# Two more warming products ahead of the first transposition of x

## The chip, the cores and the metric

The kernel runs on the eight cores of one Trainium2 chip, one launch, one batch element to a core; no core reads another's data. The metric is device time in microseconds (us), that of the slowest core. A core has TensorE (PE: matrix products; PEld is its weight load), VectorE (DVE), ScalarE (ACT), GpSimd (POOL) and SyncE (SP, which issues most loads).

## What is computed

Two attention layers over x (8 x 112 x 256) and a context y (8 x 375 x 256), all in float32. The first has 16 heads of 16 and adds three branches:

```python
x = _layernorm(tgt, ln1_g, ln1_b)
q, k, v = (_heads(t) for t in jnp.split(x @ sa_wqkv, 3, axis=-1))
wei = softmax(where(causal & not padded, einsum('bhtd,bhsd->bhts', q, k) * scale, -inf))
result = tgt + _merge(einsum('bhts,bhsd->bhtd', wei, v)) @ sa_wproj + sa_bproj
xq, xs = _layernorm(result, ln2_g, ln2_b), _layernorm(src, ln2_g, ln2_b)
# cross attention of 16 heads: q2 = xq @ ed_wq; k2, v2 = split(xs @ ed_wkv)
result = result + _merge(softmax(q2 k2^T * scale) v2) @ ed_wproj + ed_bproj
h = relu(_layernorm(tgt, ln3_g, ln3_b) @ ff_w1 + ff_b1)
result = result + h @ ff_w2 + ff_b2
```

The second has one head, q1 of that result, k1 and v1 of the raw context, a mask over the keys, and adds its input: `out = softmax(where(mask == 0, -1e9, q1 k1^T)) v1 + result`.

## The kernel before

Every core keeps all weights and its own x and y in SBUF. The PSUM is used as eight banks of 512 columns. Each engine's work is written as a list of steps (PE_ORDER, ACT_ORDER, DVE_ORDER), and an engine takes its list strictly in order; nothing schedules at run time. Steps are tied by semaphores: a step of TensorE that fills a bank tells the engine that empties it, and a step that reuses a bank waits until its last tile is emptied. `@b` in PE_ORDER is the bank.

The head of PE_ORDER is what matters here. A step `warm n k @b` (L704) issues n products of the all-zero tile `warm` (128 x 128, against 128 x 512 columns, bf16) into bank b, with nobody reading the result; k only tells the steps apart. `sa_hide r @b` (L733) is one product of the same size, which zeroes a bank that later takes the scores. VectorE sets `warm` to zero first, and TensorE waits for that once (`warm_set`), ahead of its first step. `cols` (L709) transposes the 28 rows of gains and biases. `x_T 1` and `x_T 0` (L717) transpose the two halves of xhat, x after its first normalization; both wait for `xhat_set`. xhat comes from the load of x, statistics on VectorE (L467, L471, L474), the reciprocal root on GpSimd (L311) and one VectorE step (L490). `pad` (L713) is a product of one row for the padding mask. Then `sa_hide 0`, the four steps of k and q (L723, sixteen products of 112 columns in float32), and `sa_s` (L744, the 32 small products of the first scores). ScalarE and VectorE empty x_T into x1T (L355, L478), which k and q read.

TensorE waits for a bank in a `warm` step only if a tile was emptied from that bank earlier in the list:

```python
if kind == "warm":
    b = int(step.partition("@")[2])
    if BEFORE[step]:
        pe.wait_ge(emptied[b], BEFORE[step])
    for _ in range(n):
        mm(banks[:, b, :], warm[:, 0:P], warm[:, :], start=True, stop=True)
```

Of the kernel before, what the change touches and what calls it, by code (L numbers as in the profile page):

```python
# [38 lines left out]
def steps(text):  # L39
# [5 lines left out]

PE_ORDER = steps("""
    warm 1 2 @0, sa_hide 2 @1, warm 1 4 @2, warm 1 1 @3, warm 1 6 @4, warm 1 5 @5, sa_hide 1 @6, cols @7,
    sa_hide 3 @0, warm 1 3 @2, x_T 1 @3, x_T 0 @4, pad @5, sa_hide 0 @2, k 0 @7, k 1 @3, q 0 @4, q 1 @5, sa_s,
    y_raw 0 @7, y_raw 1 @4, v @5, k1 1 @3, k1 0 @7, sa_t 3 @4, sa_t 1 @0, sa_t 0 @6, ffn_up 5 @2, ffn_up 4 @5,
    ffn_up 0 @1, sa_t 2 @6, y_T 0 @4, ffn_up 2 @3, sa_R 0 @0, sa_pv 0 @2, sa_pv 2 @1, sa_pv 1, sa_pv 3, ffn_up 3 @6,  # L50
    sa_R 1 @0, ffn_up 1 @2, y_T 1 @3, sa_half @0, sa_proj, ffn_up 7 @1, k2 0 @4, k2 1 @3, ln2_T 0 @6, ln2_T 1 @0,
# [925 lines left out]
```

## Time and profile before

| what | us |
|---|---|
| median of three runs (57.8 to 57.9) | 57.8 |
| the profiled execution's own time | 58.01 |
| its span, first to last instruction, on core 5, the slowest | 56.21 |
| spans of all eight cores | 54.2 to 56.2 |
| busy on core 5: TensorE, weight load, VectorE, ScalarE, GpSimd | 52.1, 38.6, 37.2, 28.8, 10.7 |

The page shows one execution on its slowest core. The trace holds all eight cores, and each can be asked for its timeline. The times in a timeline count from the first instruction of that core. A product's busy time is modelled at its end, so of products that follow each other the distance of their starts is the better measure. The page's clock line gives the granted clock of TensorE in tenths of full speed; TensorE has two levels, 1.2 and 2.4 GHz.

### The profile page before, as it was taken

The numbers are of one execution on the slowest core, as the hardware profiler recorded it, in microseconds if no ns is written. First come the engines' busy times: TensorE is split into PE (matmuls) and PEld (weight loads), VectorE is DVE, ScalarE is ACT, GpSimd is POOL, SyncE is SP. The second block draws the span as 40 slices with busy tenths as digits, with TensorE's granted clock in tenths as the row PEclk, the third lists the DMA queues.
The fourth block names the chain that finished last, engine by engine and source line by source line (L and its number), as shares of the span: only waits on it lengthen the run. The fifth ranks groups of instructions, "written<-read, shape, count | busy, mean of one in ns | idle before, by whom it ended". The sixth has DMA issues, their size and how long they took to land.

```text
span 56.2 us, 1379 instructions; the slowest of 8 cores (54.2 to 56.2 us)
## 1 busy us (share of the span) xinstructions
PE 52.1 (93%) x447; PEld 38.6 (69%) x447; DVE 37.2 (66%) x109; ACT 28.8 (51%) x86; POOL 10.7 (19%) x30
## 2 busy tenths in 40 slices
PE   1999999999999999999999999999999999999830
PEld 0322399885589889767857575569998899585710
DVE  1037862999998764846999898979694333279230
ACT  0820391149968814304537998899999120007200
POOL 4934000028992060068000000000000000000000
PEclk9999999999999999999999999999999999999999
DMA  0498999989996899910000000000000000000011
GB/s 0 137 147 187 294 298 334 344 258 322 299 206 41 206 405 424 281 34 0 0 12 0 6 0 0 0 0 0 0 0 12 0 0 0 0 12 0 0 40 41
DMA packets 2690, 6.10 MB, mean 108 GB/s; under 512 B 320, under 2 KB 1020, under 8 KB 2428
## 3 DMA queue, kind: packets, MB, share of 16 engines
q1 hardware_dynamic: 2640, 6.00, 38.9%
q8 instruction: 4, 0.07, 0.5%
q10 hardware_dynamic: 44, 0.01, 0.1%
q14 instruction: 2, 0.02, 0.1%
HBM read 5.90 MB, written 0.11 MB: 107 GB/s over the span
## 4 chain that ended last, share of the span: by engine, by line
PE 85%; DMA 5%; DVE 3%; POOL 1%; issue 1%; ACT 1%
PE banks L686 18%; PE banks L691 11%; PE banks L864 8%; PE banks L842 6%; PE banks L855 6%; PE banks L723 6%; DMA x_in<-x 5%; PE banks L874 4%; PE banks L923 3%; PE banks L755 3%; PE banks L900 3%; PE banks L792 2%; PE banks L744 2%; PE banks L885 2%; PE banks L765 2%; PE banks L780 2%
## 5 line engine op out<-in xcount | busy, mean ns | idle before, releaser
L422 ACT ACTIVATE prob<-banks,mx_x 112x375 f32<-112x375 f32 x16 | 9.0, 572 | 1.6 <-DVE mx_x L611 1.4
L611 DVE TENSOR_REDUCE mx_x<-banks 112x1 f32<-112x375 f32 x16 | 7.8, 542 | 0.9 <-PE banks L855 0.8
L864 PEld LDWEIGHTS banks<-identf,prob 112*128 112x128 f32 x48 | 4.8, 140 | 0.8 <-ACT prob L422 0.5
L864 PE MATMUL banks<-identf,prob 112*128 112x112 f32 x48 | 5.3, 260 | 0.0
L686 PEld LDWEIGHTS banks<-x3T,w_sb 128*128 128x128 f32 x32 | 4.1, 191 | 0.8 <-ACT prob L422 0.5
L686 PE MATMUL banks<-x3T,w_sb 128*128 128x112 f32 x32 | 4.6, 280 | 0.0
L311 POOL TENSOR_TENSOR rstd<-veps,half 112x1 f32<-112x1 f32 (+1 forms) x3 | 2.0, 670 | 12.0 <-DVE veps L474 12.0
L704 PE MATMUL banks<-warm 128*128 128x512 bf16 x6 | 3.2, 630 | 1.2 <-DVE warm L480 1.2
L842 PE MATMUL banks<-w_sb,hT 128*112 128x256 f32 x16 | 4.0, 385 | 0.0
L330 POOL TENSOR_SCALAR yhat<-y_in,rstd,shift 128x256 f32<-128x256 f32 x3 | 3.6, 1223 | 0.1
L855 PE MATMUL banks<-k2T,qT_x 32*112 32x375 f32 x32 | 3.6, 518 | 0.0
L448 ACT ACTIVATE l1p<-banks,l1neg 112x256 f32<-112x256 f32 (+1 forms) x2 | 0.8, 415 | 5.0 <-DVE l1neg L632 5.0
L842 PEld LDWEIGHTS banks<-w_sb,hT 128*112 128x112 f32 x16 | 2.6, 177 | 0.9 <-issue 0.5
L422 ACT ACTIVATION_READ_ACCUMULATOR prob<-banks,mx_x 112x1 f32 x16 | 3.2, 202 | 0.0
L425 ACT COPY prob2T<-banks 128x448 f32<-128x448 f32 x7 | 3.2, 559 | 0.0
L691 PE MATMUL banks<-wkv_sb,xsT 128*128 128x256 f32 x12 | 3.2, 386 | 0.0
L691 PE MATMUL banks<-wvT_sb,yT_sb 128*128 128x256 f32 x12 | 2.9, 381 | 0.0
L587 DVE COPY prob2T<-banks 128x448 f32<-128x448 f32 x5 | 2.9, 617 | 0.0
L686 PE MATMUL banks<-yT_sb,wkT_sb 128*128 128x375 f32 x8 | 2.8, 487 | 0.0
L686 PE MATMUL banks<-xsT,wkv_sb 128*128 128x375 f32 x8 | 2.7, 480 | 0.0
L874 PE MATMUL banks<-prob2T,v2z 128*32 128x112 f32 x96 | 2.5, 260 | 0.0
L733 PE MATMUL banks<-warm 128*128 128x512 bf16 x4 | 2.5, 620 | 0.0
(146 smaller groups left out, 103.6 us busy)
## 6 DMA issues: line engine op xcount, KB each, us to landing
w_sb<-w SPq DMA_DIRECT2D x2, 1024.0 KB, 13.2
wq_sb<-wq SPq DMA_DIRECT2D x3, 256.0 KB, 10.4
wproj_sb<-wproj SPq DMA_DIRECT2D x2, 256.0 KB, 11.8
wkv_sb<-wkv SPq DMA_DIRECT2D x1, 512.0 KB, 11.0
y_in<-y SPq DMA_DIRECT2D x1, 384.0 KB, 5.8
wk_sb<-wk SPq DMA_DIRECT2D x1, 256.0 KB, 3.9
wv_sb<-wv SPq DMA_DIRECT2D x1, 256.0 KB, 6.2
wkT_sb<-wkT SPq DMA_DIRECT2D x1, 256.0 KB, 6.9
```

Of the source, the lines that this page charges most:

```text
L330: pool.tensor_scalar(yhat[:, j, :], y_in[:, j, :], rstd[:, 2 + j:3 + j], shift[:, j:j + 1], ALU.mult, ALU.subtract).then_inc(yhat_set, 1)
L422: act.activation(prob2[:, h, 0:J], tile(t)[0:T, 0:J], ACT.Exp, bias=mx["x"][:, h:h + 1], accum_out=sums["x"][:, h:h + 1]).then_inc(emptied ...
L425: act.copy(prob2T[:, n, r, :, :], tile(s)[:, 0:NR * T].rearrange("p (q t) -> p q t", q=NR))\
L611: dve.tensor_reduce(mx["x"][:, h:h + 1], tile(f"x_s {n} {r}")[0:T, 0:J], AX.X, ALU.max, negate=True)\
L686: last = mm(t, wt[:, c, c0:c0 + P], rhs[:, c, :], start=(c == 0), stop=(c == CC - 1))
L691: last = mm(t, src[c], wt[:, c, c0:c0 + width], start=(c == 0), stop=(c == CC - 1))
L704: mm(banks[:, b, :], warm[:, 0:P], warm[:, :], start=True, stop=True)
L723: last = mm(t[:, 0:T], (wk if kind == "k" else wq)[:, c, P * n:P * n + P], x1T[:, c, :], start=(c == 0), stop=(c == CC - 1))
L842: last = mm(of_bank("ffn_d 0")[0:T, 0:C], hT[:, n, :], w2[:, n, :], start=(n == 0), stop=(n == FC - 1))
L855: mm(of_bank(s)[0:T, 0:J], qT["x"][rows_r, c, :], k2T[rows_r, b, c, :], start=True, stop=True)\
L864: last = tr(t[:, T * i:T * i + T], prob2[:, h, P * r:P * r + P], identf[0:T, 0:T])
L874: last = mm(t[W * i:W * i + W, 0:T], v2z[:, r, b, P * c + W * i:P * c + W * i + W], prob2T[:, n, r, i, :], start=(b == r == 0), stop=(b == ...
```

## The change

Two steps of one product each are put into PE_ORDER after `warm 1 3 @2` and ahead of `x_T 1`, on the same bank 2:

```diff
-    sa_hide 3 @0, warm 1 3 @2, x_T 1 @3, x_T 0 @4, pad @5, sa_hide 0 @2, k 0 @7, k 1 @3, q 0 @4, q 1 @5, sa_s,
+    sa_hide 3 @0, warm 1 3 @2, warm 1 7 @2, warm 1 8 @2, x_T 1 @3, x_T 0 @4, pad @5, sa_hide 0 @2, k 0 @7, k 1 @3, q 0 @4, q 1 @5, sa_s,
```

On TensorE, between the transposition of the gains and biases (cols_in) and that of x (xhat), the order of the program differs in one row:

```order
 L709 MATMUL banks<-identf,cols_in 128x28
 L733 MATMUL banks<-warm 128x512
-L704 MATMUL banks<-warm 128x512
+L704 MATMUL banks<-warm 128x512 x3
 L717 MATMUL banks<-identf,xhat 128x112 x2
 L713 MATMUL banks<-padb,onesb 112x112
```

One warming product has become three; what stands before and behind is the same, and so are the lists of all other engines.

## Rows read from the trace of the kernel before

**Rows 1.** List of cores: span and mean granted TensorE clock of each

```profile
core 0: 54.6 us, clock 1.000
...
core 3: 54.2 us, clock 1.000
core 4: 56.0 us, clock 1.000
core 5: 56.2 us, clock 1.000
core 6: 54.5 us, clock 0.999
```

**Rows 2.** Page, core 5: clock in 40 slices; shares of the chain by engine

```profile
PEclk9999999999999999999999999999999999999999
...
PE 85%; DMA 5%; DVE 3%; POOL 1%; issue 1%; ACT 1%
```

**Rows 3.** Chain of waits, core 5, head: start us, us, what

```profile
5.26 0.42 DVE xhat L490
...
7.17 3.29 PE banks L723 x16
```

**Rows 4.** Timeline of TensorE, core 5: start, us, line, out<-in, count [idle before]

```profile
2.02 1.91 PE L704 MATMUL banks<-warm 128*128 128x512 bf16 x4
...
4.93 0.63 PE L704 MATMUL banks<-warm 128*128 128x512 bf16 x1
5.73 0.63 PE L717 MATMUL banks<-identf,xhat 112*128 112x112 f32 x2 [0.17 <-DVE xhat L490]
...
7.06 2.02 PE L723 MATMUL banks<-x1T,wk_sb 128*128 128x112 f32 x8
...
10.50 1.05 PE L744 MATMUL banks<-kT_sa,qT_sa 32*112 32x112 f32 x32
```

**Rows 5.** Timeline of TensorE, core 4

```profile
4.53 0.61 PE L733 MATMUL banks<-warm 128*128 128x512 bf16 x1
4.92 0.63 PE L704 MATMUL banks<-warm 128*128 128x512 bf16 x1
5.35 0.58 PE L717 MATMUL banks<-identf,xhat 112*128 112x112 f32 x2
5.86 0.34 PE L713 MATMUL banks<-padb,onesb 1*112 1x112 bf16 x1
6.13 0.61 PE L733 MATMUL banks<-warm 128*128 128x512 bf16 x1
6.62 2.02 PE L723 MATMUL banks<-x1T,wk_sb 128*128 128x112 f32 x8
...
10.27 1.08 PE L744 MATMUL banks<-kT_sa,qT_sa 32*112 32x112 f32 x32
```

**Rows 6.** Timeline of TensorE, core 6

```profile
5.87 0.34 PE L713 MATMUL banks<-padb,onesb 1*112 1x112 bf16 x1
...
6.63 1.12 PE L723 MATMUL banks<-x1T,wk_sb 128*128 128x112 f32 x8
...
8.76 1.05 PE L744 MATMUL banks<-kT_sa,qT_sa 32*112 32x112 f32 x32
```

**Rows 7.** Timeline of TensorE, core 7

```profile
4.42 0.39 PE L733 MATMUL banks<-warm 128*128 128x512 bf16 x1
4.64 0.38 PE L704 MATMUL banks<-warm 128*128 128x512 bf16 x1
5.48 0.41 PE L717 MATMUL banks<-identf,xhat 112*128 112x112 f32 x2 [0.45 <-DVE xhat L490]
```

**Rows 8.** Timeline of TensorE, core 3

```profile
4.93 0.45 PE L704 MATMUL banks<-warm 128*128 128x512 bf16 x1
5.21 0.36 PE L717 MATMUL banks<-identf,xhat 112*128 112x112 f32 x2
...
8.39 1.05 PE L744 MATMUL banks<-kT_sa,qT_sa 32*112 32x112 f32 x32
```

## The prediction

> **What bounds the kernel now.** I read the list of cores first, because the time is that of the slowest of eight cores that run one program on data of one shape. Six cores end at 54.2 to 54.6 us; cores 4 and 5 end at 56.0 and 56.2 [rows 1]. So 1.6 us and more of the time belong to two cores alone, and a step that helps or hurts only the other six moves the time by nothing until they pass these two. The profiled execution took 58.01 us with a span of 56.21 on core 5, so 1.80 us lie around the span. The three runs shown have a median of 57.8; less 1.80 that is a span of 56.0, which is core 4's. Core 5 had its x later than core 4. I take core 4 for the typical late core and make the sum against both.
>
> Then the chain of waits on core 5: after the load of x come xhat, the two transpositions of x (L717), the products of k and q (L723) and the scores (L744) [rows 3, 4], and from there to the end nearly every piece is TensorE's; the chain gives it 85% of the span [rows 2]. TensorE is the bound, and what it loses at the head should arrive at the end.
>
> That it does arrive is read from the timeline of several cores. From the first score (L744) to the end of the span core 3 has 54.2 - 8.39 = 45.8 us, core 6 has 54.5 - 8.76 = 45.7, core 4 has 56.0 - 10.27 = 45.7 and core 5 has 56.2 - 10.50 = 45.7 [rows 1, 4 to 6, 8]. The scores begin anywhere in a stretch of 2.1 us, and the rest takes the same time on each of them. No later wait, weight load or other engine takes up a delay or cuts a gain. **The span is the start of L744 plus 45.74 us**, and only the head has to be forecast.
>
> Where does the head of cores 4 and 5 lose its time? From the first product of k to the first score core 6 needs 8.76 - 6.63 = 2.13 us, core 4 needs 10.27 - 6.62 = 3.65 and core 5 needs 10.50 - 7.06 = 3.44 [rows 4 to 6]. The eight products of k take 1.12 us on core 6 and 2.02 us on cores 4 and 5: TensorE at the upper of its two levels (2.4 GHz) there, at the lower (1.2 GHz) here. The clock line of the page is no help, since it reads full speed through the whole span [rows 2]; the length of one form of product tells the level. A warming product (512 columns) starts (1.91 - 0.63)/3 = 0.43 us after the one before it on core 5 [rows 4], which is 1.2 GHz, and 4.64 - 4.42 = 0.22 us after it on core 7 [rows 7], which is 2.4 GHz. All cores begin at the lower level and leave it at different times: core 7 before 4.64, core 3 by its transpositions at 5.21 (0.36 us for both, against 0.58 on core 6), core 6 just after its last product of 0.61 us at 6.13, cores 4 and 5 not before the end of q, near 10 us (on core 5 the sixteen products of k and q take 3.29 us of the chain, 0.21 each, and k's eight alone 1.12 on core 6) [rows 3 to 8].
>
> What TensorE did before that is the clue. Core 4 and core 6 did the same work at the same time to within 0.01 us: transpositions at 5.35 and the last hiding product at 6.13 (core 6's rows of these two read as core 4's do, and are not repeated), the padding at 5.86 and 5.87, k at 6.62 and 6.63 [rows 5, 6]. One is at the upper level when k begins and the other is not. So this program stands at an edge, and a core on the wrong side of it pays 3.65 - 2.13 = 1.52 us. Core 5 is on the wrong side too, and did less: its xhat came late, and TensorE stood idle for 0.17 us before the transpositions at 5.73 [rows 4]. The stretch from the end of the last warming product to k is the thin one in all cores: two small transpositions, one product for the padding, one hiding product.
>
> **The change part by part.** It adds two products of 512 columns on bank 2, each with a weight load of its own, between the warming product at 4.92 and the transpositions. Nothing is removed and nothing changes place; ScalarE, VectorE, GpSimd and the DMA queue have the same rows. No wait comes with them: bank 2 has had no tile to be emptied yet, and the weights were set by 1.19. The next thing behind them on TensorE is the first transposition, which waits for xhat, and behind it are padding, the hiding product, k and q.
>
> The price of the two: 2 x 0.43 = 0.86 us at the lower level, 2 x 0.22 = 0.44 at the upper. What hides a part of it is the idle time of TensorE until xhat is there. On core 4 the transpositions follow the warming product without a gap (4.92 + 0.43 = 5.35 [rows 5]), so they move by the full 0.86, to 6.21. On core 5 they move from 5.73 to 4.93 + 0.43 + 0.86 = 6.22, by 0.49. On core 6 by 0.86 to 6.21. On core 7 the products end at 4.64 + 0.66 = 5.30, before its transpositions at 5.48, and cost nothing [rows 7]; on core 3 at most 0.44 us [rows 8]. Such cores stay near 54.6 and are out of the question.
>
> What the products may give: on core 4 and core 5 TensorE is then busy without a gap from 4.53 to 6.21 with products of full width, ahead of the thin stretch, where it had 0.82 us of them before. Core 6 crossed the edge with no more than it has today. I therefore expect every core to be at the upper level when k begins. The head after the transpositions is then core 6's: 8.76 - 5.35 = 3.41 us from the first transposition to the first score, which has the transpositions and the hiding product at the lower level, and k and q at the upper. Sum: 6.21 + 3.41 = 9.62, plus 45.74 is a span of **55.36**, plus 1.80 is **57.16 us**. Against the profiled 58.01 that is -0.85 (core 5: +0.49 for the later start, 3.41 in place of 10.50 - 5.73 = 4.77 for the rest, -1.36); against core 4's 57.8 it is -0.65 (+0.86, and 3.41 in place of 4.92, -1.51). Core 6 and those like it become 0.86 slower, and as slow as the late ones: the gain is what remains of 1.5 us when all cores pay 0.86.
>
> The bounds of this case: if the level rises while the second new product runs, that one takes 0.22 and the transpositions 0.36 instead of 0.58, together some 0.4 us less (56.8). If it rises one product of k late, or xhat comes later than 6.21, some 0.2 more (57.4).
>
> Of what such a late rise can cost, the trace says 1.52 us, 2.7% of the span, and the sum uses that. The Trainium skill ("TensorE: Matmul & The Clock Gate", Part 1) says that the ramp penalty is under 1% of a typical kernel span and that one should not fit to a count of cold products. By that page at most 0.56 us could be won, less than the 0.86 that two products cost, and the change would come out near +0.3; the cores of this trace differ by more than that, so the measurement decides, and the page's outcome is given a chance below.
>
> **The rivals.** *The late cores stay late.* The thin work is only moved to 6.21 to 7.5, and a core whose level would rise on what it does then may still miss it; cores 4 and 6 show how little separates the two. The mechanism is k and q at the lower level behind transpositions that start 0.86 later: k at 6.62 + 0.86 = 7.48, the scores 3.44 to 3.65 later at 10.9 to 11.1, a span of 56.7 to 56.9, and 58.5 us (to 58.7), slower by 0.7. It decides from the point where one of the eight cores still runs k at 0.23 us a product. Against it speaks that the two cores would have twice the wide products ahead of the thin stretch that core 6 had. 17 in 100.
>
> *The level rises in the middle.* k runs low and q high on the slowest core: 9.62 + 0.9 (2.02 less 1.12) = 10.5, a span of 56.3, 58.0 us: no change, to slightly slower. This would be near the outcome by the page's rule. 5 in 100.
>
> *No core is late even without the products.* Which cores are late is not set by the program, as cores 4 and 6 show, so an execution of the kernel before could have none; it would take 54.6 + 1.8 = 56.4, and the changed kernel, at 57.15 all the same, would be slower by 0.75. Against it: three runs between 57.8 and 57.9, and a profile at 58.0, all as long as a late core makes them. 5 in 100.
>
> *More is won.* Every core reaches the upper level before the second new product, and no start moves by more than 0.44: 54.6 to 54.9, 56.4 to 56.7 us. Core 6, at the lower level until past 6.13, speaks against it. 3 in 100.
>
> **How the numbers follow.** My forecast, 57.15 us, has 70 in 100, with a range of its own of 56.8 to 57.4. With the third rival, at the same time, it makes 75, and the second brings 80 up to 58.0. As the forecast's own bounds can be missed as well, the range goes on to the first rival's 58.5, and leaves out what is under 56.8. A measurement of this kernel tells about 0.2% (0.12 us) from no change. Faster: the forecast and the last rival, 0.73. Same: the second, 0.05. Slower: the first and the third, 0.22.
>
> **What would show it.** In the changed kernel's profile the eight spans should lie closer together, the slowest near 55.4, and more of them at it. On every core the eight products of k should take 1.12 us, none 2.02. On cores that are low until then the transpositions should start near 6.2 and L744 near 9.6; span less L744 should still be 45.7. A core with k at 2.02 and L744 past 10.5 shows the first rival; spans of 54.9 at most show the last one; a remainder other than 45.7 would mean that something behind the scores does take up time, and that the sum is wrong where I hold it safest.

## The result and the profile after

The changed kernel takes 57.14 us in the median of four runs (57.09 to 57.14), the kernel before 57.85 (57.8 to 58.01): a ratio of 0.987, with a 95% interval of 0.985 to 0.989. It is 1.3% faster. The profiled execution took 57.09 us with a span of 55.3 on the slowest core. One execution of the kernel before, of those run beside the experiments below, took 63.8 us with a granted clock of 0.85 to 0.96 on four of its cores, and is counted nowhere.

The list of cores of the changed kernel, which answers to [rows 1] (span, mean granted clock):

```profile
core 0: 54.4 us, clock 1.000
core 1: 55.3 us, clock 1.000
core 2: 54.7 us, clock 1.000
core 3: 55.2 us, clock 1.000
core 4: 54.9 us, clock 1.000
core 5: 55.3 us, clock 1.000
```

Nobody is at 56 any more, and three cores share the end. The timeline of TensorE on core 5, the slowest, answers to [rows 4] (start, us, line, tile, count):

```profile
4.92 1.49 PE L704 MATMUL banks<-warm 128*128 128x512 bf16 x3
6.20 0.55 PE L717 MATMUL banks<-identf,xhat 112*128 112x112 f32 x2
...
6.87 0.39 PE L733 MATMUL banks<-warm 128*128 128x512 bf16 x1
7.45 1.11 PE L723 MATMUL banks<-x1T,wk_sb 128*128 128x112 f32 x8 [0.19 <-ACT x1T L355]
...
9.57 1.05 PE L744 MATMUL banks<-kT_sa,qT_sa 32*112 32x112 f32 x32
```

The two new products are part of the first row: three products in 1.49 us, all at the lower level (0.43 us from start to start, 0.63 for the last). The transpositions start at 6.20 without idle time. Then the level rises: the hiding product at 6.87 takes 0.39 us, where the same product took 0.61 before [rows 5], and the eight products of k take 1.11, as on core 6 before [rows 6], not 2.02. From the first score to the end: 55.3 - 9.57 = 45.7 us.

Core 4 of the same execution gets the higher level a little earlier, in its second new product:

```profile
4.92 1.25 PE L704 MATMUL banks<-warm 128*128 128x512 bf16 x3
6.01 0.36 PE L717 MATMUL banks<-identf,xhat 112*128 112x112 f32 x2
...
9.19 1.05 PE L744 MATMUL banks<-kT_sa,qT_sa 32*112 32x112 f32 x32
```

and core 2 has it before the three warming products, which then take 0.81 us together:

```profile
4.65 0.81 PE L704 MATMUL banks<-warm 128*128 128x512 bf16 x3
5.29 0.36 PE L717 MATMUL banks<-identf,xhat 112*128 112x112 f32 x2
...
8.47 1.05 PE L744 MATMUL banks<-kT_sa,qT_sa 32*112 32x112 f32 x32
```

Seven of the eight cores end 45.7 us after their first score. Core 2 does not: 54.7 - 8.47 = 46.2 us. VectorE waits there for a sum on GpSimd (xb) that itself waits for the load of a bias (bproj):

```profile
21.26 0.42 DVE L599 TENSOR_TENSOR res<-banks,xb 112x256 f32<-112x256 f32 x1 [0.44 <-POOL xb L334]
```

The chain of waits of core 5 answers to [rows 3] (start, us, what), and below it the chain's shares from the page, to [rows 2]:

```profile
5.13 1.28 PE banks L704 x3
6.41 0.36 PE banks L717 x2
6.86 0.45 ACT x1T L355
...
7.45 2.01 PE banks L723 x16
```

```profile
PE 92%; issue 1%; DVE 1%; ACT 1%
```

The load of x and its statistics have left the chain. The head is now bound by the warming products themselves, and the sixteen products of k and q take 2.01 us of it in place of 3.29.

### The profile page after: what moved, and what is told of

It reads as the page before. It is cut to its first block, busy times and chain, and to the rows that moved or that the text cites. A ratio compares the mean times of both kernels' runs of the same rounds, so it can differ in the third digit from the quotient of the medians.

```text
span 55.3 us, 1383 instructions; the slowest of 8 cores (54.4 to 55.3 us)
## 1 busy us (share of the span) xinstructions
PE 51.2 (93%) x449; PEld 37.7 (68%) x449; DVE 37.1 (67%) x109; ACT 28.7 (52%) x86; POOL 10.7 (19%) x30
## 4 chain that ended last, share of the span: by engine, by line
PE 92%; issue 1%; DVE 1%; ACT 1%
PE banks L686 18%; PE banks L691 11%; PE banks L864 9%; PE banks L842 7%; PE banks L704 6%; PE banks L855 6%; PE banks L874 4%; PE banks L723 4%; PE banks L733 3%; PE banks L923 3%; PE banks L755 3%; PE banks L900 3%; PE banks L792 2%; PE banks L744 2%; PE banks L885 2%; PE banks L765 2%
## 5 line engine op out<-in xcount | busy, mean ns | idle before, releaser
L704 PE MATMUL banks<-warm 128*128 128x512 bf16 x8 | 4.0, 630 | 1.2 <-DVE warm L480 1.2
L704 PEld LDWEIGHTS banks<-warm 128*128 128x128 bf16 x8 | 1.1, 140 | 2.8 <-issue 1.7
```

## The experiments

A core is called late below when it runs k at the lower level. That can be read only in the one execution of each run that has a profile; of the others only the spans are known, and there a core counts as late by a span of 55.9 us or more (for e4_four, where all cores start later, see there). Which cores are late, and whether any is, differs from one execution to the next, and it belongs to the kernel; so all executions are counted, and for each kernel the count of those with a late core stands beside the time. For the kernel before, run beside the others, that makes 51 executions: 46 with at least one late core (57.7 to 59.6 us) and 5 without (56.5 to 56.7); in all 95 of 408 cores were late. Code and step lists are cut to the changed places; `...` stands for what is left out.

### Idle time in place of products

```diff
-    sa_hide 3 @0, warm 1 3 @2, x_T 1 @3, ...
+    sa_hide 3 @0, warm 1 3 @2, hold, x_T 1 @3, ...
...
+            act.wait_ge(held, 1)
+            act.copy(slack[:, :], warm[:, 0:448]).then_inc(free, 1)
...
+                    if s == "warm 1 3":
+                        last.then_inc(held, 1)
+                if kind == "hold":
+                    pe.wait_ge(free, 1)
```

> The kernel before, with TensorE held still between its last warming product and the first transposition of x for about as long as the two new products take: it waits there for one copy of 448 columns on ScalarE (about 0.6 us with the handing over), and computes nothing. Theory (the products are wide work that a core at the lower level lacks before the thin stretch): idle time gives nothing of it, so more cores than two begin k at the lower level. On those, transpositions near 6.2, the eight products of k in 2.0 us, scores at 10.6 to 11.1, time 58.2 to 58.7. Rival (it is enough that k begins 0.86 us later, whatever TensorE does until then): every core has k in 1.12 us, scores near 9.6, time 57.1 to 57.2.

Measured: 59.61 us (59.57 to 59.75, four executions), 1.027 of the kernel before (1.021 to 1.033), three or four late cores in each. TensorE on core 4 (in this kernel the lines stand 8 lower: L725 is x_T, L731 k and q, L752 the scores):

```profile
6.21 0.63 PE L725 MATMUL banks<-identf,xhat 112*128 112x112 f32 x2 [0.65 <-ACT slack L352]
...
7.54 2.02 PE L731 MATMUL banks<-x1T,wk_sb 128*128 128x112 f32 x8
...
11.19 1.85 PE L752 MATMUL banks<-kT_sa,qT_sa 32*112 32x112 f32 x32
```

The transpositions start when those of the changed kernel do, 6.21 against 6.20, and the time is worse by 2.5 us. A later start alone is not what helps, and the rival falls. The size was wrong, though: I expected 58.7 at most. The last row shows why. The level now rises so late that the 32 scores run at the lower level too, 1.85 us against 1.05, and the products behind them begin at 12.97.

### The same products behind the thin stretch

```diff
-    ... sa_hide 0 @2, k 0 @7, ...
+    ... sa_hide 0 @2, warm 1 7 @7, warm 1 8 @7, k 0 @7, ...
```

> The same two products of 512 columns, but behind the thin stretch, between the last hiding product and the first product of k, on bank 7. Theory (they have to stand ahead of the thin stretch and fill the wait for xhat): cores whose x comes in time begin k near 7.4 at the upper level and have scores near 9.6; a core whose xhat comes late still stands idle before the transpositions, may have k in 2.0 us and scores near 10.9 to 11.1, so the time is 57.1 where no such core is, and up to 58.6 where one is. Rival (only the number of products ahead of k counts): no core with k in 2.0 us in any execution, 57.1 to 57.2.

Measured: 58.71, 56.84, 58.67 and 58.67 us: three of four executions with late cores, three or four in each. In the profile cores 2, 3 and 5 are late; core 3 is the worst of them:

```profile
5.91 0.64 PE L717 MATMUL banks<-identf,xhat 112*128 112x112 f32 x2 [0.36 <-DVE xhat L490]
...
7.15 1.06 PE L704 MATMUL banks<-warm 128*128 128x512 bf16 x2
8.00 1.89 PE L723 MATMUL banks<-x1T,wk_sb 128*128 128x112 f32 x8
...
11.23 1.05 PE L744 MATMUL banks<-kT_sa,qT_sa 32*112 32x112 f32 x32
```

All three have their transpositions later than 5.35, the time at which the warming products end at the lower level (core 2 at 5.68, core 5 at 5.55), so TensorE waited for xhat there. The number of products ahead of k is that of the changed kernel; where they stand decides, and ahead of the transpositions they also fill that wait. The rival, that only the number counts, falls.

### One product, and four

```diff
-    ... warm 1 3 @2, x_T 1 @3, ...
+    ... warm 1 3 @2, warm 1 7 @2, x_T 1 @3, ...
```

> One new product in place of two, at the same place. By the sum each product costs 0.43 us on the slowest core while that core is at the lower level, so transpositions near 5.78, scores near 9.2, a span of 54.9 and 56.7 us, if one is enough to bring every core to the upper level before k. Theory: one is close to enough; if some core is still late, k takes 2.0 us there, scores come at 10.5 to 10.7 and the time is 58.0 to 58.3. Rival (two are needed): late cores in every execution, 58.0 to 58.3.

> The kernel with one new product once more, on the same chip as e9_one_bproj, with more executions. Theory (one product is close to the edge but mostly enough): 56.7 to 57.0, with at most a rare execution at 58 or more in which one core has k in 2.0 us. Rival (that four executions had no such core was luck): a third or more of the executions at 58 or more.

Measured: e3_one 56.77 us (56.71 to 56.95, four executions, no late core), 0.978 of the kernel before (0.973 to 0.983); e10_one_again 56.88 (six executions: 56.61, 56.72, 56.82, 56.94, and two with one late core, 58.27 and 58.51). Core 4 of e3_one:

```profile
4.92 1.06 PE L704 MATMUL banks<-warm 128*128 128x512 bf16 x2
5.78 0.58 PE L717 MATMUL banks<-identf,xhat 112*128 112x112 f32 x2
...
9.18 1.05 PE L744 MATMUL banks<-kT_sa,qT_sa 32*112 32x112 f32 x32
```

Transpositions at 5.78 and scores at 9.18 are the numbers of the sum. One product is enough most of the time and 0.4 us cheaper than two; the lateness does not vanish at one, it becomes rarer: 2 of these 10 executions against 46 of 51. On how rare, the expectation of e10_one_again was too hopeful: two in six, a third, is what it had called the rival.

```diff
-    ... warm 1 3 @2, x_T 1 @3, ...
+    ... warm 1 3 @2, warm 1 7 @2, warm 1 8 @2, warm 1 9 @2, warm 1 10 @2, x_T 1 @3, ...
```

> Four new products in place of two, at the same place: what one costs when the level is no longer in question. Theory: the third and fourth bring nothing and cost 0.22 to 0.43 us each on the slowest core, by whether that core has reached the upper level by then: transpositions near 6.6 to 7.06, scores near 10.0 to 10.3, time 57.5 to 57.9. Rival (more products bring the level earlier, or are hidden): 57.1 to 57.2, as with two.

Measured: 57.94 us (57.32 to 58.01, ten executions, no core with k in 2.0 us in the profile). Core 6, the slowest:

```profile
4.93 2.34 PE L704 MATMUL banks<-warm 128*128 128x512 bf16 x5
7.06 0.41 PE L717 MATMUL banks<-identf,xhat 112*128 112x112 f32 x2
...
10.29 1.05 PE L744 MATMUL banks<-kT_sa,qT_sa 32*112 32x112 f32 x32
```

Five products take 2.34 us, 0.43 each: on this core the level rises with the last of them. Two more than the change has cost 0.8 us and bring nothing, just above the top of what the theory gave (57.9). Lateness is out of the question: a late core would end at 7.06 + 4.77 + 45.7 = 57.5 us or later (4.77 from the transpositions to the scores, as on core 5 before [rows 4]), and no span is over 56.2. Of the 0.8 us some 0.7 stand ahead of the scores (10.29 against 9.57 to 9.60); behind them core 6 takes 56.2 - 10.29 = 45.9 us, 0.2 more than in the changed kernel, and where that comes from stays open.

### The order alone

```diff
-    ... warm 1 3 @2, x_T 1 @3, x_T 0 @4, pad @5, sa_hide 0 @2, k 0 @7, ...
+    ... warm 1 3 @2, sa_hide 0 @2, x_T 1 @3, x_T 0 @4, pad @5, k 0 @7, ...
```

> No new product: the last hiding product, which the program needs anyway, is moved ahead of the two transpositions, so that as many wide products stand in the head as before, one more of them ahead of the thin stretch and one less in it. Theory (what counts is how much wide work a core has done by the time k begins, and idle time and thin work are the lack of it): the order alone adds none, so there are still cores with k in 2.0 us in most executions; transpositions near 5.8, on late cores scores at 10.4 to 10.8, time 57.9 to 58.3. Rival (the order is what counts: the wide work has to stand ahead of the thin stretch): no late core, transpositions near 5.8, k near 6.9 to 7.0, scores near 9.1, time 56.7.

Measured: 56.69, 58.50, 59.44 and 56.79 us; two of four executions with late cores, one and two of them. Neither side wins. The order alone does not suffice. Without a late core the time is the rival's 56.7; whether late cores become rarer is not shown, since two of four executions against 46 of 51 can still be chance.

```diff
-    ... sa_hide 1 @6, cols @7, sa_hide 3 @0, warm 1 3 @2, x_T 1 @3, ...
+    ... sa_hide 1 @6, sa_hide 3 @0, warm 1 3 @2, cols @7, x_T 1 @3, ...
```

> No new product: only the small transposition of gains and biases moved behind the last warming product, so that the gap between two wide products is closed. Theory: cores whose xhat comes early enough have their transpositions near 5.25, k in 1.12 us and scores near 8.7; cores whose xhat comes later than that stand idle and some of them begin k at the lower level, scores near 10.3 to 10.6; time 56.3 to 56.6 in executions without such a core and 57.8 to 58.3 with one, so the median depends on how often xhat is late. Rival (the gap does not matter): late cores as often as in the kernel before, 57.8 to 58.3 in nearly every execution.

Measured: 58.19 us (ten executions: 56.66, 56.78 and 56.92 without a late core, 58.08 to 58.43 and once 60.39 with one). In the profile cores 4 and 5 are late. Core 5:

```profile
5.38 0.64 PE L717 MATMUL banks<-identf,xhat 112*128 112x112 f32 x2
...
6.71 2.02 PE L723 MATMUL banks<-x1T,wk_sb 128*128 128x112 f32 x8
...
10.37 1.13 PE L744 MATMUL banks<-kT_sa,qT_sa 32*112 32x112 f32 x32
```

Its transpositions were not held up at all, so my condition (late only where xhat is late) is wrong: closing the gap between two products is not enough even for a core with its x in time. Cores 0 and 1 of this profile did the same to within 0.01 us up to 6.22 and have k in 1.12. Seven of ten against 46 of 51 is too close to show that late cores become fewer.

The two together, one new product and the gap closed:

```diff
-    ... sa_hide 1 @6, cols @7, sa_hide 3 @0, warm 1 3 @2, x_T 1 @3, ...
+    ... sa_hide 1 @6, sa_hide 3 @0, warm 1 3 @2, warm 1 7 @2, cols @7, x_T 1 @3, ...
```

> One new product, and the small transposition of gains and biases (L709) moved behind the last warming product, so that the wide products follow each other without the 0.37 us that lie between two of them there. By the sum: the wide work ends near 5.44 on a core at the lower level, the small transposition takes some 0.22, the transpositions of x start at 5.66 to 5.7 in place of 5.78, scores near 9.1, a span of 54.8, time 56.6 to 56.7. Theory: no late core, since the gap that is closed was lack of wide work too. Rival (VectorE now copies gains and biases later and holds up x1T, so that k starts as late as with one product at the old place or later): 56.8 to 57.0.

Measured: 57.00 us (56.97 to 57.03, six executions, no late core), 0.981 of the kernel before (0.978 to 0.985). Core 7, which ends at 55.2:

```profile
5.57 0.30 PE L709 MATMUL banks<-identf,cols_in 28*128 28x28 f32 x1
5.80 0.63 PE L717 MATMUL banks<-identf,xhat 112*128 112x112 f32 x2
...
9.26 1.05 PE L744 MATMUL banks<-kT_sa,qT_sa 32*112 32x112 f32 x32
```

No lateness, as the theory had it, but the time is the rival's (56.8 to 57.0). The small transposition starts at 5.57 and not at 5.44, so those of x are no earlier than with one product alone (5.80 against 5.78), and the rest takes 55.2 - 9.26 = 45.9 us. The rival's reason, that k is held up, is a small part of it: k begins 7.13 - 5.80 = 1.33 us after the transpositions on core 7, against 7.05 - 5.78 = 1.27 on core 7 of e3_one.

### What comes behind the head

Core 6 of e7_cols_late had its scores at 8.31, and yet its span is 55.2, 46.9 us later. The longest piece of its chain of waits:

```profile
6.46 14.38 DMA bproj_sb<-bproj
```

A bias of 112 KB lands at 20.8, and the sum of x and bproj on GpSimd waits for it. Core 2 of the changed kernel showed the same, and on core 1 of e3_one it showed in small (GpSimd and VectorE; idle time before the row in brackets):

```profile
20.96 0.73 POOL L334 TENSOR_TENSOR xb<-x_in,bproj_sb 112x256 f32<-112x256 f32 x1 [5.02 <-DMA bproj_sb<-bproj]
...
21.79 0.42 DVE L599 TENSOR_TENSOR res<-banks,xb 112x256 f32<-112x256 f32 x1 [0.29 <-POOL xb L334]
```

```diff
             load_weight("w1", w1, w1_d)
+            load("bproj", bproj[:, :], bproj_d.to_broadcast([T, C]))
             load_weight("wproj", wproj, wproj_d)
...
             load_weight("wvT", wvT, wvT_d)
-            load("bproj", bproj[:, :], bproj_d.to_broadcast([T, C]))
```

> One new product as in e3_one, and the load of the projection's bias (bproj) moved ahead in SyncE's queue, from behind wvT to right behind w1. With one product, core 1 of that profile had its scores as early as core 4 (9.18) and still ended 0.3 us later: bproj landed at 20.96 there, and the sum of x and bproj held up VectorE by 0.29 us. Theory (with the head shortened this load is the next thing that is late): with bproj early the end follows the scores by 45.7 us on every core again, the slowest span is 54.9, the time 56.6 to 56.7 in every execution. Rival (all loads share the same engines, so what is gained for bproj is lost for wproj or the other weights that now land later): 56.7 to 57.0, as with one product alone.

Measured: 56.78 us (six executions: 56.72 to 56.87, and one with a late core at 58.44). Without it, on the same chip, the executions of e10_one_again without a late core were at 56.61 to 56.94. On core 0:

```profile
15.92 0.72 POOL L334 TENSOR_TENSOR xb<-x_in,bproj_sb 112x256 f32<-112x256 f32 x1
```

The sum comes at 15.2 to 16.3 on the eight cores, against 18.1 to 20.1 in e10_one_again; GpSimd still waits for the load on two of them, by 0.8 us at most, and VectorE on none. On every core the end follows the scores by 45.7 us (on core 0 by 54.9 - 9.18). The times cannot be told apart, and are those of the rival: the load held up one core now and then, and it is seldom the slowest. The theory is right on the wait and its worth is not shown.

### Two products again, and one and a half

> The changed kernel once more, on the chip of the other runs of this call, to compare one product and two. Theory: 57.1 to 57.2 in every execution, no core with k in 2.0 us. Rival (that four executions had no late core was luck): some execution at 58.3 or more.

> The changed kernel with two products on the same chip, with more executions. Theory: 57.1 to 57.2 in each of them, no core with k in 2.0 us. Rival (two products are at an edge as well, only further off): one execution or more at 58.4 or above.

Measured: e8_two_again 57.10 us (56.90 to 57.21, four executions), 0.983 of the kernel before (0.977 to 0.989); e12_two_more 57.14 (57.08 to 57.15, six). With the first four that is fourteen executions of the changed kernel without a late core: no span is over 55.4, where a late core would end near 6.2 + 4.8 + 45.7 = 56.7, and on all 24 cores of the three profiles k takes 1.11 or 1.12 us.

```diff
-    ... warm 1 3 @2, x_T 1 @3, ...
+    ... warm 1 3 @2, warm 1 7 @2, warmhalf 1 8 @2, x_T 1 @3, ...
...
+                if kind == "warmhalf":
+                    mm(banks[:, 2, 0:256], warm[:, 0:P], warm[:, 0:256], start=True, stop=True)
```

> One and a half new products: one of 512 columns and one of 256. The step between one product (rare executions with a late core: 3 of the 16 so far) and two (none of 8). By the sum the half costs 0.21 us on a core at the lower level: transpositions near 6.0, scores near 9.4, a span of 55.1, time 56.9 to 57.0. Theory (the more wide work, the fewer late cores, and a half is worth a half): no late core or one execution in six at 58.4, median 56.95. Rival (only whole products help, or the small one disturbs): 57.1 or more, or late cores as often as with one.

Measured: 56.95 us (56.91 to 57.06, six executions, no late core), against 57.14 (57.08 to 57.15) for two products and 58.02 for the kernel before on the same chip. Core 2, with the half product in L706, x_T in L719 and the scores in L746:

```profile
5.78 0.42 PE L706 MATMUL banks<-warm 128*128 128x256 bf16 x1
5.99 0.58 PE L719 MATMUL banks<-identf,xhat 112*128 112x112 f32 x2
...
9.39 1.05 PE L746 MATMUL banks<-kT_sa,qT_sa 32*112 32x112 f32 x32
```

The numbers of the sum came out: 5.99, 9.39, 55.1 (55.2 on core 4, the slowest), 56.95. By its times this version beats both: the slowest of its six is under the fastest of the six with two products, and only executions of the kernel before without a late core (1 of 11 here, 56.54) are shorter. Six executions do not show that it is never late; with one product 3 of 16 (e9_one_bproj among them) were. Nor is it shown that two products are safer than one: none late of 14 against 3 of 16 would come by chance about once in seven times. Against the kernel before (46 of 51) all three doses stand clear.

## Why the prediction held, and where it did not

**The bound and the identity.** That two cores alone set the time, and that the span is the start of L744 plus 45.74 us, carried the forecast: 9.57 + 45.7 = 55.3 on core 5, for 9.62 and 55.36 in the sum. That no later wait cuts a gain was put too widely. It held for scores at 8.4 to 10.5 us in the profile before, but in the changed kernel core 2, with the earliest scores, failed it by 0.5 us: the sign that the prediction itself had named as one against its sum. The rest leans on when bproj lands; two cores of e3_one failed by 0.3 and 0.5 us, and core 6 of e7_cols_late by 1.2. The forecast did not suffer, since the cores that end last have their scores a microsecond later than core 2.

**The price of the two products.** 0.86 us on a core at the lower level: core 5 starts its transpositions at 6.20, for 6.21 and 6.22 in the sum. e3_one, e11_half and e4_four confirm 0.43 us a product. On core 2, at the upper level by then, three products take 0.81 us, and its span of 54.7 is far from the end, as the sum had it for such cores.

**The gain.** Every core has k at the upper level, as far as fourteen executions show it. That it is the products and not the later start is shown by e1_idle, that they must stand ahead of the transpositions by e2_behind. How much of it is the filled wait for xhat and how much the added work is not separated: e5_hide_first and e7_cols_late, which add no product, lie between the kernel before and the changed one, and by too few executions to be told from the kernel before. Why one core rises early and another, with the same work at the same time, late stays open.

**The rivals.** The first, late cores that stay late, did not come about, but its price was sized for one case of two: 58.5 us in the prediction, 59.6 in e1_idle with the transpositions at the same time. The term was taken from cores 4 and 5, where the level rose by the first scores. Core 7 of e1_idle is such a core and has the price of the prediction (scores at 10.98, a span of 56.7); on cores 1, 3 and 4 the level rises later, and the scores cost another 0.8 us (57.7 to 57.8). The reading of the rows was loose here: the prediction has both late cores at the lower level to the end of q, but q took 1.59 us on core 5 and 1.90 on core 4 before, so on core 5 the level rose within q. The third, that no core is late even without the products, is real: 5 of 51 executions of the kernel before. With 5 in 100 for a whole comparison it was given about the right weight, since a median hides one execution in ten, but the three runs on which I set it aside were weak ground: at one in ten, three runs miss it about three times in four. That all four executions of the kernel before in the result had a late core (57.8 us and more) was likely, by the same count two cases in three, and to that extent the gain found there is luck.

**The size of the ramp.** The Trainium skill ("TensorE: Matmul & The Clock Gate", Part 1) puts the ramp penalty under 1% of a typical span. Here a late core loses 1.5 us (3.65 against 2.13 us for k and q [rows 5, 6]), 2.7% of its span, and e1_idle and the changed kernel lie 2.5 us apart, 4.3%; the measurement decides. By the figure of that page of the Trainium skill (an estimate: 1% of the span of 56.2, 0.56 us) the change would have made the kernel slower.

## What to carry to other kernels

Where one program on several cores ends at different times, compare the cores' timelines before anything else: the length of one form of product tells the level of TensorE's clock on each, and the slowest core may be slow in one stage only. Warming work is a trade: each product costs its own time on the cores that are still at the lower level, and it pays as long as it keeps a core from doing real work there, so try one, one and a half and two and count the executions in which a core is late, not the median alone. Put it ahead of the stretch with little work, where it also fills a wait for a load.

## What the runs showed of the hardware

The clock line of the page and the list of cores read 1.00 for cores 4 and 5 before, whose products take twice their time; in the lists of the executions without a profile 4 of the 95 late cores stand at 0.97 and the others at 0.99 or more. So the granted clock cannot be relied on to show the lower level at the head of this kernel, and the length of a product does (0.43 against 0.22 us for 512 columns, 0.61 against 0.39 for one with its end).

Cores that did the same work at the same time to within 0.01 us came to the upper level 3 us and more apart (cores 4 and 6 before, cores 1 and 5 of e7_cols_late). The Trainium skill ("TensorE: Matmul & The Clock Gate", Part 1) says that the moment varies from run to run, by some 0.5 us, since the chip's watch on the engine does not start with the kernel. The 95 late cores among 408, in ever other places, agree that it varies; its size is 3 us and more here, and the measurement decides.

A small load behind large ones can land 14.4 us after its issue (bproj in e7_cols_late, 112 KB), and between 11.4 and 13.1 on the cores of e10_one_again; moved behind w1 it lands 9.5 to 12.2 us after an earlier issue.
